# Half gathers for float32 pieces, an earlier first norm and moved weight conversions in an attention and mixture-of-experts kernel

### What is the reference?

```python
# x: (2, 4096, 2048), 16 heads of 128; 8 experts with hidden size 1024
def attn(x):                                  # after a LayerNorm
    q, k, v = split_heads(x @ Wqkv + bqkv)
    for each block of tokens:                 # jax.lax.scan
        scores = q_b @ k_b.T * intra_decay
        o = scores @ v_b + (q_b * q_decay) @ S
        S = blk_decay * S + (k_b * k_decay).T @ v_b
    return merge_heads(o) @ Wout + bout
def ffn(x):                                   # after a LayerNorm
    top_logits, top_idx = jax.lax.top_k(x @ w_gate, 2)
    weights = jax.nn.softmax(top_logits)
    h = silu(sorted_x ragged_dot wi_0) * (sorted_x ragged_dot wi_1)
    return sum over the 2 experts of weights * (h ragged_dot wo)
x = x + attn(layernorm(x))
x = x + ffn(layernorm(x))
```

### Which lines change?

Three things change together.

1. The float32 pieces are gathered in two halves of 128 x 4096 elements instead of four quarters of 128 x 2048, so a block issues two gathers for each such piece. The waits of the last piece (d_w5) follow. Role 3 now converts six pieces instead of five (14 more conversions), and gathers its sixth as two halves of bfloat16.
2. The norm of the first tile and its transposes are issued before the branch on the core's number; the gate weights have their own semaphore and come later. On role 0 the load of the first query weights waits for the norm of the second tile, and that of the second pass's key and value weights for the ninth.
3. Conversions: two or three are issued near the end of pass 0 (convert_first); in later passes each group is issued behind the load of the next key and value weights instead of ahead of it, and the groups grow. Roles 1 and 2 have none left for the projection stage, role 0 has 8 there instead of 10.

```diff
-NCONVP = (3, 4, 5, 5)
+NCONVP = (3, 4, 5, 6)
...
-        CONVERTS = ((4, 4, 4, 4, 4, 4, 4, 4), (6, 6, 7, 7, 7, 7, 7, 4), (8, 8, 9, 9, 9, 9, 9, 4), (9, 10, 9, 9, 9, 9, 9, 6))[r]
+        CONVERTS = ((4, 4, 4, 4, 4, 4, 4, 4), (7, 7, 7, 7, 7, 7, 7, 4), (9, 9, 9, 9, 9, 9, 9, 5), (11, 11, 11, 11, 11, 11, 11, 5))[r]
+        FIRST = ((8, 10), (15, 17, 19), (25, 27), (30, 32))[r]
...
         def wcount(b, c):
-            return 32 + (16 if c < NCVP else 64) * b
+            return 32 + (16 if c < NCVP else 32) * b
...
             def load_wq(p):
                 if p == 0:
-                    if r > 0:
-                        po.wait_ge(a_ln, 8)
+                    po.wait_ge(a_ln, 8 if r > 0 else 2)
...
+            def convert_first(i):
+                po.wait_ge(p_kv, FIRST[i])
+                convert(1)
...
             load_wq(0)
+            if r == 0:
+                po.wait_ge(a_ln, 9)
             load_wkv(1)
+            for i in range(len(FIRST)):
+                convert_first(i)
             po.dma_start(out=d_xn[N * P:(N + 1) * P, :], in_=d_zero).then_inc(d_initp, 16)
             for p in range(1, NPAIR):
                 load_wq(p)
-                convert(CONVERTS[p - 1])
                 if p + 1 < NPAIR:
                     load_wkv(p + 1)
+                convert(CONVERTS[p - 1])
...
             def gather_f(b, c, q):
-                i = (b * NF + c - NCVP) * 4 + q
-                po.indirect_dma_start(target(c)[:, q * C:(q + 1) * C], None, d_w4,
-                                      bass.IndirectOffsetOnAxis(ap=s_widx4[:, i:i + 1], axis=0),
-                                      bounds_check=last_row4, oob_is_err=False).then_inc(d_w5[q] if c == 5 else d_w[c], 16)
+                i = (b * NF + c - NW + NF) * 2 + q
+                if NCVP == NW:
+                    po.indirect_dma_start(piece(c)[:, q * 2 * C:(q + 1) * 2 * C], None, d_wb2,
+                                          bass.IndirectOffsetOnAxis(ap=s_widx2[:, i:i + 1], axis=0),
+                                          bounds_check=last_rowb2, oob_is_err=False).then_inc(d_w5[q], 16)
+                    return
+                po.indirect_dma_start(target(c)[:, q * 2 * C:(q + 1) * 2 * C], None, d_w2,
+                                      bass.IndirectOffsetOnAxis(ap=s_widx2[:, i:i + 1], axis=0),
+                                      bounds_check=last_row2, oob_is_err=False).then_inc(d_w5[q] if c == 5 else d_w[c], 16)
...
                     gather_w(b, 4)
-                    for i in range(4):
-                        po.wait_ge(p_f2, 8 * (b - 1) + 5 + i)
+                    for i in range(2):
+                        po.wait_ge(p_f2, 8 * (b - 1) + 6 + 2 * i)
                         gather_f(b, 5, i)
...
-                    if half == 1 and hc % 2 == 0:
-                        te.wait_ge(d_w5[hc // 2], 16 * (b + 1))
+                    if half == 1 and hc % 4 == 0:
+                        te.wait_ge(d_w5[hc // 4], 16 * (b + 1))
...
+    def first_norm_vector(ve):
+        ve.memset(s_eps[:], 1e-5).then_inc(v_set, 1)
+        ve.wait_ge(d_xl[0], 16)
+        for q in range(4):
+            ve.bn_stats(s_stat[:, 6 * q:6 * q + 6], s_xi[0][:, 512 * q:512 * (q + 1)]).then_inc(v_own, 1)
+        ve.wait_ge(v_own, 4)
+        ve.bn_aggr(s_aggr[:, 0:2], s_stat[:, 0:24]).then_inc(v_agg, 1)
+        ve.wait_ge(a_std, 1)
+        ve.reciprocal(s_rstd[:, 0:1], s_rstd[:, 0:1]).then_inc(v_own, 1)
+        ve.wait_ge(v_own, 5)
+        ve.tensor_scalar(s_nmr[:, 0:1], s_aggr[:, 0:1], s_rstd[:, 0:1], -1.0, ALU.mult, ALU.mult).then_inc(v_nmr, 1)
+
+    def first_norm_scalar(act):
+        act.wait_ge(v_set, 1)
+        act.wait_ge(v_agg, 1)
+        act.activation(s_rstd[:, 0:1], s_aggr[:, 1:2], AF.Sqrt, bias=s_eps[:]).then_inc(a_std, 1)
+        act.wait_ge(v_nmr, 1)
+        act.activation(s_xh0[:, :], s_xi[0][:, :], AF.Identity, bias=s_nmr[:, 0:1], scale=s_rstd[:, 0:1]).then_inc(a_ln, 1)
+
+    def first_transposes_tensor(te):
+        te.wait_ge(d_id, 16)
+        te.wait_ge(a_ln, 1)
+        for i in range(2):
+            for q in range(8):
+                ch = 8 * i + q
+                tp = te.transpose(pbankb(6 + i, KB)[:, q * P:(q + 1) * P], s_xh0[:, ch * P:(ch + 1) * P], c_ident)
+            tp.then_inc(p_tp, 1)
...
+    numbers = [engine.partition_id() for engine in (nc.sync, nc.gpsimd, nc.scalar, nc.vector, nc.tensor)]
+    first_norm_vector(nc.vector)
+    first_norm_scalar(nc.scalar)
+    first_transposes_tensor(nc.tensor)
     for e, engine in enumerate((nc.sync, nc.gpsimd, nc.scalar, nc.vector, nc.tensor)):
-        number = engine.partition_id()
+        number = numbers[e]
```

More of the change, by code:

```diff
@@ L38 @@
 NTH = NTM
-NCR = 8 + 8 + NE * NTH + 64 + NBM + NBM + 1 + 4 + 1 + NW + 4 * NW
+NCR = 8 + 8 + NE * NTH + 64 + NBM + NBM + 1 + 5 + 2 + NW + 2 * NW
 def build_program():
@@ L69, in build_program @@
     d_aT = dram("aTd", [NPAIR - 2, P, 256 * OWN[3]], BF16, "Internal")
-    d_w4 = d_wffn.rearrange("r (q c) -> (r q) c", q=4)
+    d_wb2 = d_wb.rearrange("r (q c) -> (r q) c", q=2)
+    d_w2 = d_wffn.rearrange("r (q c) -> (r q) c", q=2)
     B = 18 * KiB
@@ L86, in semn @@
         return [sem(name + str(i)) for i in range(n)]
+    d_wgl = sem("d_wgl")
     d_id, d_const, d_wkvl, d_wql, d_bkvl = sem("d_id"), sem("d_const"), [semn("d_wkvl" + k, 4) for k in "ab"], sem("d_wql"), semn("d_bkvl")
@@ L91, in build_program @@
     d_init, d_initp, d_rtl, d_cv, d_ms = sem("d_init"), sem("d_initp"), sem("d_rtl"), semn("d_cv"), semn("d_ms")
-    d_w5 = semn("d_w5", 4)
+    d_w5 = semn("d_w5", 2)
     d_mt, d_xg, d_w, d_sc = semn("d_mt", 4), semn("d_xg", 3), semn("d_w", NW - 1), [semn("d_s" + k, NYB) for k in "ab"]
@@ L242, in role_program @@
         o = TAB * KiB
-        NF = NW - NCVP
+        NF = max(NW - NCVP, 1)
         s_t64 = nxt("s_t64", [P, NE * NTH], F32)
@@ L256, in role_program @@
         s_widx = nxt("s_widx", [P, NB * NCVP], U32)
-        s_wr4 = nxt("s_wr4", [P, NB], F32)
-        s_widx4 = nxt("s_widx4", [P, NB * 4 * NF], U32)
+        s_wr2 = nxt("s_wr2", [P, NB], F32)
+        s_widx2 = nxt("s_widx2", [P, NB * 2 * NF], U32)
         s_mt = nxt("s_mt", [P, NB * NMT], F32)
@@ L270, in role_program @@
         c_b, c_bp = rtcols(NBM)[:, 0:NB], rtcols(NBM)[:, 0:NB]
-        c_p, c_pws, c_pw4, c_w128, c_w512 = rtcols(1), rtcols(4), rtcols(1), rtcols(NW), rtcols(4 * NW)
-        c_pw = c_pws[:, NCVP - 3:NCVP - 2]
+        c_p, c_pws, c_pw2, c_w128, c_w256 = rtcols(1), rtcols(5), rtcols(2), rtcols(NW), rtcols(2 * NW)
+        c_pw = c_pws[:, NCVP - 2:NCVP - 1]
+        c_pw2 = c_pw2[:, 1:2] if NCVP == NW else c_pw2[:, 0:1]
         def xr(tt):
@@ L458, in convert @@
                 done = min(done + n, NCONV)
+            def convert_first(i):
+                po.wait_ge(p_kv, FIRST[i])
+                convert(1)
             def load_first(c):
                 if c == 5:
-                    for q in range(4):
-                        cs = slice(q * C, (q + 1) * C)
+                    for q in range(2):
+                        cs = slice(q * 2 * C, (q + 1) * 2 * C)
                         po.dma_start(out=piece(5)[:, cs], in_=d_wffn[5 * P:6 * P, cs]).then_inc(d_w5[q], 16)
@@ L687, in evict_q @@
                 act.wait_ge(p_q, NQ * p + i + 1)
+                if p == 0 and i == 0:
+                    act.wait_ge(v_set, 3)
                 if p >= 1:
@@ L691, in evict_q @@
                                bias=s_bq[:, 2 * p + hh:2 * p + hh + 1]).then_inc(a_q, 1)
-            act.wait_ge(v_set, 1)
-            std(0, 0)
-            first_norm(0)
+            evict_t(0)
             std(1, 1)
             first_norm(1)
-            evict_t(0)
             std(2, 0)
@@ L701, in scalar_program @@
             std(3, 1)
-            act.wait_ge(v_set, 3)
+            act.wait_ge(v_set, 2)
             for t in range(ND):
@@ L793, in vector_program @@
         def vector_program(ve):
-            own = 0
+            own = 5
             def then_own(inst):
@@ L799, in then_own @@
                 inst.then_inc(v_own, 1)
-            ve.memset(s_eps[:], 1e-5).then_inc(v_set, 1)
             def stats(n, xsl, par):
@@ L897, in evict_q @@
                                         s_bq[:, 2 * p + hh:2 * p + hh + 1], row, ALU.add, ALU.mult).then_inc(v_qd, 1)
-            first_stats(0)
-            scales(0, 0)
+            evict_t(0)
             first_stats(1)
             scales(1, 1)
[L903 to L907, removed]
             first_stats(2)
             scales(2, 0)
+            ve.wait_ge(d_id, 16)
+            ve.wait_ge(d_const, 3 * 16)
+            ve.tensor_scalar(s_negs[:], s_slo[:], -1.0, None, ALU.mult).then_inc(v_set, 1)
             first_stats(3)
             scales(3, 1)
+            ve.wait_ge(d_wgl, 16)
+            ve.tensor_copy(s_wg[:], s_wgf[:]).then_inc(v_set, 1)
             ve.wait_ge(a_con, ND + 1)
@@ L1042, in vector_program @@
```

(24 more changed lines are left out.)

### Where does the old version spend its time?

How to read it: one execution, slowest core, us unless ns; L and a number is a source line. 1 busy time by engine, 2 the same in 40 slices (tenths; PEclk the granted TensorE clock), 3 DMA queues, 4 the chain that set the end, 5 groups by cost and what they waited for, 6 DMA issues and landing times.

```text
span 1777.9 us, 23298 instructions; the slowest of 8 cores (1698.5 to 1777.9 us)
## 1 busy us (share of the span) xinstructions
PE 1416.9 (80%) x7652; PEld 687.2 (39%) x7774; DVE 623.6 (35%) x1401; ACT 363.3 (20%) x665; POOL 717.3 (40%) x686
## 2 busy tenths in 40 slices
PE   1789999999999477678238787877888787878886
PEld 0445555555554133333113333333333343433342
DVE  2643343344334024446423332332333333232331
ACT  1642233233233012223200101010101111101010
POOL 1001100000011112343326676767676676767654
PEclk9899999999999688888568989999899898989898
DMA  9539999999999999998287696979797796964200
GB/s 209 177 63 183 113 131 128 131 127 111 138 139 138 177 182 198 159 221 192 72 104 135 163 216 164 212 164 204 170 208 173 125 221 115 231 134 73 27 13 4
DMA packets 99603, 259.84 MB, mean 146 GB/s; under 512 B 58674, under 2 KB 59186, under 8 KB 81904
## 3 DMA queue, kind: packets, MB, share of 16 engines
q0 software_dynamic: 90800, 213.99, 71.5%
q1 hardware_dynamic: 8672, 44.19, 8.5%
HBM read 752.03 MB, written 122.97 MB: 492 GB/s over the span
## 4 chain that ended last, share of the span: by engine, by line
PE 50%; DMA 19%; another core or an unknown queue 10%; DVE 7%; issue 7%; POOL 4%; ACT 1%; DVEq 0%; SPq 0%; POOLq 0%; ACTq 0%
PE pb L1350 18%; PE pb L1145 15%; PE pb L1227 9%; DMA y<-s_xr 5%; PE pb L1368 4%; DMA s_wi<-wbd,s_widx 3%; DMA s_wo<-wout 3%; DMA s_xi__74<-xs 2%; DMA s_st<-wbd,s_widx 2%; DMA s_xr<-xs 2%; PE pb L1239 2%; DVE s_stat L805 2%; DMA s_st<-wffn_im,s_widx 1%; DVE s_wi L1079 1%
## 5 line engine op out<-in xcount | busy, mean ns | idle before, releaser
L1350 PE MATMUL pb<-s_wi,s_xgT 128*128 128x512 bf16 x1825 | 461.6, 417 | 127.5 <-DVE s_inT L1061 106.2
L1350 PEld LDWEIGHTS pb<-s_wi,s_xgT 128*128 128x128 bf16 x1856 | 193.2, 105 | 396.0 <-issue 217.7
L1145 PE MATMUL pb<-s_wkv,s_xT 128*128 128x512 bf16 x1366 | 312.9, 383 | 34.1 <-DVE s_xT L824 32.0
L547 POOL DMA_INDIRECT s_wo<-wffn_im,s_widx x224 | 222.6, 994 | 137.2 <-issue 67.5
L1079 DVE COPY s_wi<-s_st 128x2048 bf16<-128x2048 bf16 x224 | 148.3, 723 | 224.2 <-PE pb L1350 103.6
L1368 PE MATMUL pb<-s_wo,s_inT 128*128 128x512 bf16 x900 | 209.2, 384 | 18.8 <-issue 8.2
L1145 PEld LDWEIGHTS pb<-s_wkv,s_xT 128*128 128x128 bf16 x1408 | 136.1, 99 | 185.7 <-issue 38.2
L1239 PE MATMUL pb<-s_wo,s_aTa 128*128 128x512 bf16 x683 | 173.3, 410 | 38.1 <-DMA s_wo<-wout 21.7
L1227 PE MATMUL pb<-s_xT,s_wq 128*128 128x512 bf16 (+1 forms) x768 | 160.0, 364 | 7.1 <-DVE s_xT L824 5.6
L457 POOL DMA_DIRECT2D wbd<-wffn_im x42 | 22.1, 530 | 299.7 <-DMA wbd<-wffn_im 299.3
L1368 PEld LDWEIGHTS pb<-s_wo,s_inT 128*128 128x128 bf16 x928 | 89.4, 99 | 124.0 <-issue 22.7
(11 more groups left out here) (127 smaller groups left out, 1269.8 us busy)
## 6 DMA issues: line engine op xcount, KB each, us to landing
wbd<-wffn_im POOLq DMA_DIRECT2D x42, 1024.0 KB, 21.2
s_wkv<-wkv_im POOLq DMA_DIRECT2D x32, 512.0 KB, 20.8
s_xr<-xs SPq DMA_DIRECT2D x11, 1024.0 KB, 16.2
y<-s_xr SPq DMA_DIRECT2D x11, 1024.0 KB, 19.1
s_wq<-wq_im POOLq DMA_DIRECT2D x8, 1024.0 KB, 14.9
s_wo<-wout POOLq DMA_DIRECT2D x16, 512.0 KB, 43.3
s_wi<-wffn_im POOLq DMA_DIRECT2D x8, 1024.0 KB
xnd<-s_xn SPq DMA_DIRECT2D x11, 512.0 KB, 13.8
```

Source lines behind the costliest of these rows:

```text
L547: po.indirect_dma_start(target(c)[:, q * C:(q + 1) * C], None, d_w4, bass.IndirectOffsetOnAxis(ap=s_widx4[:, i:i + 1], axis=0), bounds_che ...
L1145: mm = te.matmul(pbank(s % 2), s_xT[:, t * C + ch * P:t * C + (ch + 1) * P], s_wkv[:, w0:w0 + 512], start=(ch == 0), stop=(ch == NCH - 1))
L1350: mm = te.matmul(pbank(i), lhs, s_wi[c][:, w0:w0 + 512], start=(ch == 0), stop=(ch == NCH - 1))
```

### How fast was the old version?

| what | value |
|---|---|
| time, median of 3 | 1778.86 us |
| profiled execution: its own time / span of its slowest core (core 0) | 1782.71 us / 1777.9 us |
| spans of cores 0, 1, 2, 3 | 1777.9, 1726.7, 1755.2, 1720.1 us |
| spans of cores 4, 5, 6, 7 | 1710.8, 1698.5, 1743.0, 1725.6 us |
| core 0, busy PE / DVE / ACT / POOL | 80% / 35% / 20% / 40% of the span |
| core 0, TensorE waits for VectorE's s_inT (L1061) at L1350 | 106.2 us, 23 times |
| core 0, granted clock 600 to 700 us / 800 to 900 us / 1400 to 1600 us | 0.81 / 0.74 / 0.91 |
| core 0, GpSimd busy 1400 to 1600 us | 140.53 of 200 us |
| core 2, DMA share 200 to 400 / 900 to 1000 / 1200 to 1400 us | 1.01 / 1.01 / 0.95 |
| core 3, DMA share 200 to 400 / 800 to 900 / 1400 to 1500 us | 1.00 / 0.97 / 1.00 |
| core 0, TensorE busy 0 to 50 us | 9.28 us |

### Faster or slower?

The edit cost 1.7% of the run time.

The changed kernel took 1807.62 us (median of 4, 1806.52 to 1811.91), the kernel before 1778.4 us beside it: a ratio of 1.0173, with a 95% interval of 1.015 to 1.0195. It is slower by 1.7%, clear of the noise and under 2%. Some executions of any kernel here show the cores of one die at a lower granted clock and some per cent longer; ratios and medians of single cores are taken from the others. The profiled execution took 1806.52 us, its slowest core 1802.4 us, and the slowest core is another one: core 2, or in two of the four executions core 6, which has the same role on the other die, instead of core 0.

What follows compares the result with a forecast made beforehand. The slowest core bounds the time: core 0 falls from 1778 to about 1695, core 3 goes from 1720 to about 1730, core 2 ends near 1750; that plus 5 us of launch gives 1754 us, between 1722 and 1792.

Steps and rivals of the forecast that it cites:

- the largest chance: Whole kernel: within 2% of the kernel before had chance 0.60, faster by over 2% 0.33, slower 0.07.
- the step that failed: Core 2's full DMA queues, 200 to 1100 us: moving five conversions ahead only reorders them, delaying the last output weights 40 us.
- given back in the residual stage: Core 2's residual stage, where stores of 29.48 us stand in the chain: frees about the same as the 40 us delay.
- six gather issues fewer for each block: Core 0's feed-forward blocks: six issues fewer, of 1.3 us, take back about 3 us in some 25 blocks, 75 us.
- VectorE's evict starts only when GpSimd's train of issues pauses: Core 0's feed-forward blocks: evict starts 6.51 us after VectorE fell idle; TensorE's wait is 106.2 us over the span.
- The 10 us for the earlier start: Core 0's start: 10 us gained from the earlier first norm and the postponed weight loads.
- 75 us of delay: Core 3's projection: 14 more conversions of 9 to 10 us, 126 minus 50, come to some 75 us.
- 50 us of slack: Core 3's serial queue: about 50 us of slack stand ahead of the first output weight at 970.20.
- 65 us back from the sixth piece in bfloat16: Core 3: each expert's sixth piece read in bfloat16 saves some 9 us at seven expert changes, giving 65 back.
- The rival: Cores 2 and 3: longer conversion train delays query weights, TensorE stalls every pass; 100 us on core 3, about 1825; slower 0.07.

### Why was the prediction wrong?

**The main cause.** Conversions are DMAs in GpSimd's queue that write bfloat16 copies of expert weights to device memory. The kernel became 1.7% slower (1.0173) because the moved and added conversions sit in this one serial queue ahead of loads that TensorE waits for. With everything that the change does to the conversions undone, and the half gathers and the earlier norm kept, it took 1724.95 us, 0.9749 times the kernel before. The conversions turned a gain of 2.5%, measured on one chip, into a loss of 1.4 and 1.7%, measured on two others. On core 2, which with core 6 then set the time, the last output weights (the first loads of the projection stage) landed at 1054.7 us instead of 978.8, and TensorE waited 79.4 us for them instead of 16.5. The DMA share of core 2 was 1.01 from 200 to 500 us before and after: the passes had no room for more.

The forecast was 1754 us, a gain of 1.4%, with the largest chance on a time within 2% of the kernel before. The time did stay within 2%, but on the other side: that a gain on core 0 and losses on cores 2, 3, 6 and 7 came to a small sum is no success of the reasoning.

**Core 2: the step that failed.** The prediction said that five conversions moved ahead of the output weights are only reordered in a full queue: at 9 us each 40 us of delay (five times 9 is 45), given back in the residual stage, so 1750 us. The delay was 76 us, and 33 of them came back (204.8 to 171.3 us from the last weight to the first feed-forward gather). Of the five, four stand ahead of the first output weight. They took 41 of the 46 us by which it was issued later, 10 us each, close to the price that was counted; the other 5 us were not separated. What was mis-sized is the fifth, which stands between the output weights: a conversion there holds the loads behind it until the one two before it has landed, 16 to 21 us for the last three, and the train of output weights grew from 52 to 83 us. In the runs the train went by the amount and not by the order: it was 50 to 62 us long on cores 2 and 6 wherever four conversions stood in it, and 80 to 84 us wherever five did, with the new order or the old one. And the gain was too large: nearly all of the delay was expected back and less than half of it came.

**How the parts share it on core 2.** Times in us. The end of a core is set against the kernel before on the same chip: a third one for the first row, chips A and B of the experiments for the others.

| kernel, chip | output weights issued, first and last | feed-forward stage begins | core 2 ends | core 6 ends |
|---|---|---|---|---|
| changed, first chip | 925.7, 1009.2 | 1226.2 | +46 | +54 |
| earlier norm alone, chip B | 860.8, 920.9 | 1164.3 | -5 | 0 |
| changed, chip B | 923.6, 1006.2 | 1220.8 | +46 | +45 |
| old order and five conversions put back behind the output weights, chip B | 872.2, 928.8 | 1186.3 | +7 | +14 |
| all conversions as before, chip A | 862.4, 924.8 | 1156.6 | -15 | -4 |
| five conversions put back alone, chip A | 884.2, 940.9 | 1193.5 | +27 | +38 |
| old order alone, chip A | 900.9, 982.4 | 1198.0 | +39 | +49 |

Neither part is the cause alone, and they do not add up: undone singly they give 7 and 19 us on core 2, and nothing and 8 us on core 6; undone together 39 and 32. The worth of both together is measured on one chip. The worth of each alone is a difference between chips, since the changed kernel did not run on chip A, and of the order alone it is not clear of the noise. What the rest comes from, some 20 us (the conversions in the first pass, the larger groups on the neighbouring cores, the sixth piece on role 3), was not separated.

**Core 0: right mechanism, sized short, and a cost left out.** The prediction said that six gather issues fewer for each block would take some 75 us from the feed-forward stage, since VectorE's evict starts only when GpSimd's train of issues pauses. The stage shrank by 95.5 us (888.4 to 792.9); with quarter gathers and the earlier norm alone it was 884.6 us again. TensorE's wait for VectorE's result fell from 106.2 to 3.1 us, more than counted. Its wait for gathered weights rose from 12.4 to 49.7 us in the largest group of matmuls, and these matmuls themselves, which the prediction left as they were, took 428.6 us instead of 461.6, at a mean granted clock of 0.97 instead of 0.91 from 1300 to 1500 us. The 10 us for the earlier start were 7 us with the earlier norm alone, and were not kept beside the conversions: computing began at 19.1 us instead of 39.3, but the passes ended at 593.1 instead of 572.8. TensorE waited 23.9 us for query weights that now stand behind conversions (1.5 before), and 46.7 us for output weights (21.7 before). Two conversions near the end of the first pass are enough for most of the later end of the passes: in two kernels whose queue on core 0 differs in nothing else, the passes ended at 585.7 us with them and at 564.3 without. Core 0 ended at 1724.8 and not at 1695.

**Core 3: near the mark, by other terms.** Expected were 75 us of delay, for 14 more conversions of 9 us less 50 us of slack ahead of the first output weight, and 65 us back from the sixth piece in bfloat16. The feed-forward stage began 83.7 us later and was 37.5 us shorter. The delay came near 75, but not by that sum. The queue stood idle for 15.8 us ahead of the first output weight, not 50, and that weight was issued 115 us later (1085.35 instead of 970.20); the remaining slack lay behind it, in output weights that had been loaded before they were needed: TensorE waited for none of them before the change and for 66.2 us after it. The return is the term that was mis-sized. In the chain, the gathers of a new expert's weights follow each other at 1337.99, 1397.54, 1456.80, 1513.85, 1568.71 and 1620.04 before, and at 1423.83, 1473.17, 1524.90, 1568.87, 1623.65 and 1672.88 after. That is 6.6 us less for each of the five steps on average, 33 us in all, where seven times 9 had been counted. Nor is all of it due to the sixth piece: with half gathers and five pieces the stage took 477.9 us, with the sixth 440.7 and 439.4 on the same chip. With the old order and five conversions of cores 2 and 6 put back, cores 3 and 7 still ended at 1766.7 and 1771.2 us and set the time. So even a harmless queue on core 2 would have left the kernel where it was.

**The rival.** The strongest way to a slower kernel was described as a longer train that delays query weights in every pass on cores 2 and 3, at 1825 us. The train was the cause, but it delayed the output weights. TensorE's waits for query weights came to 12.0 us on core 3, whose passes ended 14 us later, and to under 1 us on core 2. The range ended at 1792 and missed 1807.62.

### What carries over to other kernels?

When work moves within a serial DMA queue that is already full (DMA share 1.00), ask which load stands behind it and what else the waiting engine has to do at that moment. Here work moved ahead of a load that everything waits for delayed it by 76 us, and gave back 33 us where it had stood, beside computation. Count the conversions among the urgent loads as well as those ahead of them. And where several cores are within some 3% of the slowest, cost every one of them: here a gain of 95 us in core 0's last stage was hidden by 46 us of loss on two other pairs.

### What did the runs show of the hardware?

While GpSimd issues indirect DMAs, copies of other engines start late. On core 0 a copy of VectorE from PSUM to SBUF, 691 ns long, sat idle for 170.3 us in 29 blocks with twelve float32 gathers a block, and for 7.5 us with six. In 16 of the 25 blocks of the kernel before in which it waited so, it started 1.0 to 1.9 us after the last of a train of issues (at 1440.97, the train ending at 1439.9). In the other 9 it started earlier, some of them while an issue ran, so the prediction's word that it starts only when the train pauses is too strong. The Trainium skill, page "SBUF — State Buffer", section "Who interferes with whom", says that VectorE's copies in their two-port mode and GpSimd share a port pair and that the one that starts second blocks fully. The trace fits it in that VectorE waits and the length of the copy does not change; whether this copy, which reads PSUM, runs in that mode, and that it is this port, was not tried. The same section says that ScalarE never waits for another engine there. ScalarE's copy of the other half of the same tokens also sat idle in the kernel before, with a releaser that the profile doesn't know, and not at all so with half gathers and the conversions as before. Of its 20 such starts in the kernel before, 16 fell into the 0.3 us between two issues of GpSimd. The group in the first and then in the second kernel:

```profile
L761 ACT COPY s_xgT<-pb 128x1024 bf16<-128x1024 bf16 x29 | 29.3, 1011 | 90.9 <-remote 65.3 <-PE pb L1323 20.5 <-issue 5.1
```

```profile
L774 ACT COPY s_xgT<-pb 128x1024 bf16<-128x1024 bf16 x29 | 29.1, 1005 | 18.8 <-PE pb L1331 18.8
```

So that port pair does not account for ScalarE's idle time, and what holds ScalarE is open.

A second point: stores of SyncE are slower beside conversions of GpSimd's queue. The stores of the residual stage on core 2 took 15.8 to 24.8 us in the median in the five kernels with conversions in that stage (17.1 before the change), and 9.8 to 12.6 us in the three executions without (11.8 after it). The loads of the same stage show no such gain (15.7 us before, 22.2 after). The Trainium skill, page "DMA: Bandwidth & Descriptors", section "Issuing engines are not separate DMA queues", says that all issuing engines feed the same 16 DMA engines; the times of the stores agree with it.
